# A transformer block in 128 slots: experts from slot 36, exponentials five slots behind the maxima

## What was changed

The lag of the exponentials goes from 6 slots to 5, the experts of a batch begin at slot 36 instead of 40, and every step of the chain gets a new place: its steps from the heads to the shares span 10.6 slots instead of 14.5. The share rows are fetched from 2.5 slots ahead of the experts instead of 1.5, and the product x_share is placed 1.0 slot ahead of its expert instead of 1.3. No operation is added or taken away.

```diff
--- before.py
+++ after.py
@@ -51,8 +51,8 @@
 
 
 SLOTS_OF_BATCH = STEPS
-LAG = 6
-MOE_AT = 40
+LAG = 5
+MOE_AT = 36
 ROW_RING = 3
 
 PREPARE = [
@@ -60,14 +60,14 @@
     (-12.9, "split_rest"), (-12.6, "split_mid"), (-12.5, "split_low"), (-12.2, "store_parts"), (-6.4, "v_mm"),
     (20.0, "load_skip")]
 CHAIN = [
-    (23.9, "heads_all"), (24.4, "attn_mm"), (24.9, "norm_ao"), (24.95, "res_a"), (25.4, "stats_b"), (25.9, "norm_b"),
-    (26.4, "lora_t"), (26.9, "route"), (27.4, "outer"), (27.9, "outer_t"), (28.6, "lora_mm"), (28.9, "stats_bo"),
-    (29.4, "norm_bo"), (29.45, "res_b"), (29.9, "stats_c"), (30.9, "norm_c"), (31.6, "wkv_t"), (31.65, "delta"),
-    (31.9, "mix_k"), (32.1, "wkv_k"), (32.4, "mix_v"), (32.6, "wkv_v"), (32.9, "mix_r"), (33.1, "wkv_r"),
-    (33.15, "wkv_num"), (33.6, "wkv_gate"), (34.1, "wkv_mul"), (34.4, "wkv_out"), (34.9, "stats_co"),
-    (35.4, "norm_co"), (35.45, "res_c"), (35.9, "stats_d"), (36.4, "norm_d"), (36.9, "moe_t"), (37.4, "gate"),
-    (37.9, "share"), (38.4, "share_t"),
-    (56.36, "expert_sum"), (57.1, "yt"), (57.4, "stats_do"), (57.9, "norm_do"), (57.95, "res_d")]
+    (22.8, "heads_all"), (23.1, "attn_mm"), (23.55, "norm_ao"), (23.6, "res_a"), (23.95, "stats_b"), (24.35, "norm_b"),
+    (24.65, "lora_t"), (25.0, "route"), (25.35, "outer"), (25.7, "outer_t"), (26.15, "lora_mm"), (26.45, "stats_bo"),
+    (26.85, "norm_bo"), (26.9, "res_b"), (27.2, "stats_c"), (27.9, "norm_c"), (28.3, "wkv_t"), (28.35, "delta"),
+    (28.65, "mix_k"), (28.9, "wkv_k"), (28.95, "mix_v"), (29.2, "wkv_v"), (29.3, "mix_r"), (29.6, "wkv_r"),
+    (29.65, "wkv_num"), (29.95, "wkv_gate"), (30.45, "wkv_mul"), (30.65, "wkv_out"), (30.95, "stats_co"),
+    (31.35, "norm_co"), (31.4, "res_c"), (31.7, "stats_d"), (32.1, "norm_d"), (32.4, "moe_t"), (32.7, "gate"),
+    (33.1, "share"), (33.4, "share_t"),
+    (52.36, "expert_sum"), (53.1, "yt"), (53.4, "stats_do"), (53.9, "norm_do"), (53.95, "res_d")]
 STACK_DMAS = 2 * 2 * len(SLOTS)
 STACKS_AT, STACKS_EVERY = -9.9, 0.25
 
@@ -100,8 +100,8 @@
         for s in range(STEPS):
             add(base + LAG + 1 + s + 0.8, "weigh", b, s)
         for e in range(EXPERTS):
-            add(base + max(MOE_AT - 1.5, MOE_AT + 2 * e - 5.0), "share_row", b, e)
-            add(base + MOE_AT + 2 * e - 1.3, "x_share", b, e)
+            add(base + max(MOE_AT - 2.5, MOE_AT + 2 * e - 4.7), "share_row", b, e)
+            add(base + MOE_AT + 2 * e - 1.0, "x_share", b, e)
         for n in range(UNITS_E):
             odd, at = n % 2, base + MOE_AT + n // 2
             add(at + (0.5 if odd else 0.0), "expert_up", b, n)
```

## The program it belongs to

```
attention   16 heads of 8, scores - |i-j| * 0.5**h, softmax, output projection
LoRA        x @ base + sum over 8 experts of softmax gate * (x @ A) @ B[e]
recurrence  k, v, r from x mixed with its predecessor; num = num*td + exp(k)*v, den = den*td + exp(k)
            out = sigmoid(r) * num/den @ Wo
MoE         8 experts of width 512, top 2 by softmax: mean over e of share[e] * (relu(x @ W1[e] + b1) @ W2[e] + b2)
```

## Where the time went without the edit

| | before |
|---|---|
| median of 3 runs | 1125.47 us (1120.05 to 1127.52) |
| the profiled execution, time / span | 1127.18 / 1125.4 us |
| TensorE, VectorE, ScalarE, GpSimd busy | 973.7, 670.0, 537.3, 493.6 us |
| TensorE busy, 200 to 250 us (granted clock) | 35.8 us (0.69) |
| TensorE busy, 300 to 400 us (granted clock) | 97.2 us (1.00) |
| TensorE busy, 950 to 1000 us (granted clock) | 46.0 us (0.97) |
| TensorE busy, 1000 to 1050 us (granted clock) | 43.7 us (0.93) |
| GpSimd idle ahead of x_share for the share rows' DMA | 54.3 us |

### Profiler output for the unedited kernel

How to read it: one execution, slowest core, us unless ns; L and a number is a source line. 1 busy time by engine, 2 the same in 40 slices (tenths; PEclk the granted TensorE clock), 3 DMA queues, 4 the chain that set the end, 5 groups by cost and what they waited for, 6 DMA issues and landing times.

```text
span 1125.4 us, 13555 instructions
## 1 busy us (share of the span) xinstructions
PE 973.7 (87%) x4053; PEld 344.6 (31%) x4053; DVE 670.0 (60%) x2179; ACT 537.3 (48%) x1004; POOL 493.6 (44%) x831
## 2 busy tenths in 40 slices
PE   2038777677999999999999999999999999888996
PEld 1001112122333343333333333333233333333332
DVE  2037577776668676767686668766776663335100
ACT  3015564444555555565546555655555555332332
POOL 3014364534454555456545545544554455332211
PEclk9999997766999999999999999999999999999999
DMA  3644023003210231013201330142001100200200
GB/s 84 95 133 79 18 51 44 11 1 88 55 29 10 80 71 30 10 50 87 45 10 43 71 67 10 38 76 57 20 1 39 38 20 1 66 20 0 63 23 10
DMA packets 51127, 49.13 MB, mean 44 GB/s; under 512 B 7789, under 2 KB 40742, under 8 KB 51046
## 3 DMA queue, kind: packets, MB, share of 16 engines
q1 hardware_dynamic: 51054, 48.26, 19.2%
HBM read 39.18 MB, written 8.52 MB: 42 GB/s over the span
## 4 chain that ended last, share of the span: by engine, by line
PE 60%; DVE 20%; POOL 6%; issue 5%; DMA 4%; SPq 3%; ACT 2%; POOLq 0%; ACTq 0%; DVEq 0%
PE ps L637 56%; DVE biased L893 6%; PE ps L648 2%; DMA x_row<-shares 2%; DVE normed_b L878 1%; SPq L336 1%; DMA x_in<-in_x 1%; DVE mixed L968 1%; DVE normed_d L878 1%; POOL qk_parts L455 1%; DVE normed_co L878 1%; DVE normed_a L878 1%; PE ps L738 1%; POOL x_res L444 1%; POOL x_share L484 1%
## 5 line engine op out<-in xcount | busy, mean ns | idle before, releaser
L893 DVE CUSTOM_DVE_ANT_0 biased<-ps,band 128x512 bf16<-128x512 f32 x512 | 330.6, 683 | 178.5 <-PE ps L637 177.3
L469 POOL TENSOR_TENSOR probs<-probs,near 128x128 f32<-128x128 f32 x512 | 236.4, 472 | 321.9 <-ACT probs L561 317.0
L561 ACT ACTIVATE probs<-ps 128x512 f32<-128x512 f32 x512 | 279.6, 598 | 61.5 <-PE ps L637 60.6
L611 ACT ACTIVATE hidden<-ps 128x512 f32<-128x512 f32 x256 | 152.8, 597 | 290.1 <-PE ps L637 290.0
L637 PE MATMUL ps<-hidden,w 128*128 128x512 f32 x512 | 283.2, 635 | 0.0
L637 PE MATMUL ps<-x_share,w 128*128 128x512 f32 x512 | 269.9, 609 | 1.4 <-POOL x_share L484 1.4
L637 PE MATMUL ps<-k_stack,q_stack 60*128 60x512 bf16 x512 | 174.7, 412 | 76.0 <-DVE maxima L893 45.5
L637 PE MATMUL ps<-q_stack,k_stack 62*128 62x512 bf16 x512 | 166.7, 402 | 0.0
L637 PE MATMUL ps<-probs,v_aug 128*9 128x512 f32 x1024 | 145.3, 641 | 4.5 <-POOL probs L469 4.3
L637 PEld LDWEIGHTS ps<-hidden,w 128*128 128x128 f32 x512 | 81.8, 189 | 150.8 <-issue 95.0
L484 POOL TENSOR_TENSOR x_share<-x_row,h_t_d 128x512 f32<-128x512 f32 x64 | 82.9, 1296 | 101.8 <-DMA x_row<-shares 54.3
(11 more groups left out here) (193 smaller groups left out, 955.4 us busy)
## 6 DMA issues: line engine op xcount, KB each, us to landing
x_row<-shares SPq DMA_DIRECT2D x64, 256.0 KB, 3.8
qk_parts_dram<-qk_parts SPq DMA_DIRECT2D x16, 384.0 KB, 2.9
q_stack<-qk_parts_dram SPq DMA_DIRECT2D x96, 64.0 KB
k_stack<-qk_parts_dram SPq DMA_DIRECT2D x96, 64.0 KB
x_in<-in_x SPq DMA_DIRECT2D x8, 256.0 KB, 4.0
w<-in_w SPq DMA_DIRECT2D x1, 2048.0 KB
q_stack<-max_parts SPq DMA_DIRECT2D x128, 2.0 KB
x_skip<-in_x SPq DMA_DIRECT2D x8, 256.0 KB, 3.7
```

Source lines behind the costliest of these rows:

```text
L469: pool.tensor_tensor(block_, block_, near[:, HG * g + h4, :], ALU.mult).then_inc(S["near_done"], 1)
L561: act.activation(probs[:, step % 2, h4, :], ps[:, BANK_EXP[v % 2], :], ACT.Exp, scale=SLOPES[HG * (step // NT) + h4]).then_inc(S["exp_done ...
L611: act.activation(hidden[:, n % 2, :], ps[:, BANK_Z, :], ACT.Relu).then_inc(S["hidden_s"], 1)
L893: dve.tensor_tensor_reduce(biased[:, u % 2, :], ps[:, BANK_MAX[u % 2], :], band[:, (NT - 1 - i) * P:(NT - 1 - i) * P + SEQ], 1.0, LOWEST, ...
```

## Expected

TensorE was taken as the limit once the first batch's experts join, but not before. Opening about -5 us, end some 8 us back and tighter gaps +7 us sum to -6 us: 1119 us, range 1097 to 1142.

## Measured

New time over old: 1.0534, so slower.

The changed kernel takes 1184.64 us (median of 4 runs, 1183.64 to 1186.72) against 1125.97 us (median of 4 runs): 5.3% slower, ratio 1.0534 with a 95% interval of 1.0506 to 1.0562. The profiled execution has a span of 1182.5 us, 57.1 us more than before.

What follows compares the result with a forecast made beforehand.

Steps and rivals of the forecast that it cites:

- 1 us more a batch: Tighter gaps in the chain: TensorE waits for normed_b and mixed grow by 1 us a batch, +7 us in all.
- the strongest way to the other side: Drawn-in chain: 3 us for normed_b, 2 us behind the recurrence, each of seven batches; exponentials wait; +35 against -13, 1147 us.
- the forecast's 6.9 us a slot: From the first expert product (slot 40) to slot 152, at 1052.56 us, a slot takes 6.9 us.
- The 20 us to come out of the opening: Experts beginning at slot 36 take four short slots, about 20 us, out; 15 us of attention come back later.
- priced at 5.2 us each: Opening, first moe transpose at 260.70 us to first expert product at 276.73: 16.0 / 3.1 = 5.2 us a slot.
- 5 us were to be won: Opening, net: about 20 us of short slots taken out, 15 us of attention coming back beside experts, about -5 us.
- Some 8 us back: At the end, fewer expert products in the last chain's way recover some 8 us of TensorE idle time and lowered clock.
- 15 and 18 slots of experts: At the end, 15 slots of experts instead of 18 follow the last attention slot.

## Looking back

### Why the prediction was wrong

The main cause is the drawing-together of the chain, the steps that take a batch from its attention heads to its experts' shares. With the exponentials still six slots behind the maxima, the drawn chain and its experts (at 37) took 1179.3 us against 1123.8, nearly the whole of the 59 us. That the experts begin early is not needed for the loss: with the drawn chain, the lag at 5 and the experts left at 40 the kernel took 1233.2 us. The drawn chain with both the lag and the experts left where they were was not run. From batch 2 to batch 5 TensorE ran 97% busy before; now it waits 9.1 us a batch instead of 3.6, mostly because steps of the chain come up in its queue before VectorE, GpSimd and ScalarE have done what lies between them.

In what follows the opening ends with batch 1's heads, the end begins with batch 7's, and the middle is what lies between. Point by point:

- **The step that failed: "1 us more a batch" for the tighter gaps.** It was 6.0 us a batch from batch 2 to batch 5, and 43.9 us over the six batches of the middle, of which the last two lost 7.2 and 11.5 us. The mechanism was named as the strongest way to the other side, at 5 us a batch, and was sized too small in the sum. Only two waits of the kernel before were scaled, those for the second normalisation (normed_b) and the mixed inputs of the recurrence (mixed). But other gaps had little slack too: TensorE's wait ahead of the recurrence's output projection (num) was 1.0 us in the whole run before and none of it in these batches, and became 4.9 us in three batches. The slack of the whole chain is what should have been reckoned: before, batch 3 took 106.8 us from its heads to its shares (512.6 to 619.4 us) over 14.5 slots, 7.4 us a slot; the new plan gives it 10.6 slots, 73 us at the forecast's 6.9 us a slot and 78 us at 7.4, and it took 86.7 us (538.1 to 624.8). Its slots became 8.2 us long, by the waits and because TensorE's own work for the chain is packed more densely into them.
- **The waits spread through VectorE's queue.** The prediction thought of TensorE waiting for the chain's results. In the trace it also waits for maxima of attention whose scores are long there, since VectorE stands at a chain step whose input GpSimd has not finished (in one place of batch 3, 1.39 us for the residual sum x_res, then 1.26 us on TensorE). The Trainium skill, "PSUM — Partial Sum Buffer", section "Engine vs sequencer instructions", says that the queues of ScalarE, VectorE and GpSimd are strictly first in, first out and that matmuls keep program order; the trace agrees: scores begun at 609.32 us were reduced only from 612.74.
- **The 20 us to come out of the opening were not there.** The short slots of the opening were priced at 5.2 us each, and this rests on a misread row: what starts at 276.73 us is the weighing of values, and the first expert product starts at 279.46 us, which makes it 6.1 us a slot. Nor do slots set the time there. The chain does: batch 0 needed 97.7 us from its heads to the first expert product over 13.2 slots, against 108.5 us over 16.1 slots, and with the power and the reciprocal in its links replaced by shorter operations 89.2 and 94.0 us over the same slots. It began 4.8 us later, with 6.6 us of waits for the maxima's rows ahead of it, so the experts started 6.0 us earlier, not 20. From there to batch 1's heads it took 18.5 us, with part of the attention that was put off and some 20 expert matmuls in them; before it took 0.2 us. In all, batch 1's heads come 12.3 us later, 7.7 us of it TensorE's idle time, where 5 us were to be won.
- **"Some 8 us back" at the end did not come.** From batch 7's heads to the end it is 161.0 us instead of 160.1, TensorE is idle for 28.6 us of it instead of 21.0, and its granted clock there is 0.92 instead of 0.95. The forecast's 15 and 18 slots of experts are those up to the last batch's experts; 31 and 34 follow the last attention slot in all, three fewer as forecast. The last chain is bound by its own links: with fewer expert products in its way it still took 79.0 us from heads to shares (80.4 before), and with those links short the end took 146.9 us. What the chain gained was lost behind it, where 82.7 us were left instead of 80.3.
- **The shorter lag had no term in the sum.** It was named only on the other side, as a wait for the maxima's rows. That wait was real but small, 6.6 us, all of it ahead of batch 0's heads. On the old plan the lag alone took the kernel from 1125.1 to 1152.3 us.
- **What held:** TensorE has the same instructions to run and is busy 5.7 us longer. GpSimd's wait for the share rows fell from 54.3 to 16.3 us, and with it TensorE's wait for probabilities behind it, from 4.3 to 0.4 us in the whole run; no run changed this alone.

The theory that chain latency is all of it was tested by cutting links short (the power -0.5 and the reciprocal replaced by a product and an addition). In the middle that won 22.1 us in the changed kernel and 7.0 us in the one before, and in the changed kernel just the waits behind these links fell. It leaves 28.8 of the 43.9 us. Among the waits left, the one for v_aug (2.5 us in three batches) is no latency of the chain: a transpose comes right behind the projection of the values in the same PSUM bank. This, the wait for mixed and what remains for maxima are read from the trace alone; no run took them away one by one, so how the rest divides stays open.

The shorter lag is a second cost in its own right, but not one that adds up: on the drawn plan it made 3.4 us of span. Alone on the old plan it lost 8.8 us up to batch 0's heads and 16.4 us in the middle, there chiefly by putting the head transposes right behind chain steps on a shared PSUM bank (7.3 of the 9.2 us by which batches 2 to 5 grew); in the changed plan the chain lies elsewhere and these waits do not occur. With the wide chain moved one slot ahead together with the lag they do not occur either, and the kernel took 1153.6 us all the same, with 5.2 us of waits for maxima and 5.2 us for normed_b in those batches. Why that costs as much stays open.

### What to carry to other kernels

Before drawing the steps of a dependent chain together in a hand-made plan, add up its links, queueing included, and compare with the time that the new gaps give; where the links are longer, work is not moved earlier by as much as the plan says (6.0 us here instead of 20), the engines wait in their queues, and independent work behind them waits too. A chain spread over 14.5 slots with TensorE 97% busy looked like slack and was not: drawn into 10.6 slots it cost 6.0 us a batch. Moving one group of steps against the others can also put two users of one PSUM bank right behind each other, so compare the places of all steps on that bank after each move. And judge an experiment on latency in the stretch it is about: the same short links brought 41 us of span to the old plan, but only 7 of them where the two plans differ most.

### What the runs showed of the hardware

- Two users of one PSUM bank right behind each other on TensorE: with the lag alone moved from 6 to 5, TensorE stood still for 0.77 to 0.84 us each time a transpose of the heads came right behind a chain step in the same bank, as ScalarE's copy of 0.6 us stands between the two.
- GpSimd's power on 128x4 elements took 1.02 us where the product took 0.20, and VectorE's reciprocal of 128x512 elements 3.35 us where the addition took 0.53. Eight such powers and one reciprocal a batch are on the chain, and shortening them won 41 us of span in the kernel before with the same instructions on TensorE.
- The granted clock was 1.00 from batch 2 to batch 5 in both kernels, though TensorE waited 9.1 instead of 3.6 us a batch. In the opening it went between full speed and half (0.50 from 262 to 267 us before): in the mean 0.73 before (170 to 276.7 us, TensorE busy for 77.0 us of 106.7) and 0.78 after (176 to 270 us, busy for 60.7 us of 94).
